# A four-layer transformer kernel: the last FFN block in halves, half of the values projected behind it, and queries and keys projected in turn

**Profile.** One profiled execution on the slowest core, in us unless ns is written; L12 is line 12 of the kernel. 1 busy time (PEld: TensorE's weight loads), 2 busy tenths in 40 slices (PEclk: granted clock), 3 DMA queues, 4 the chain that ended last, 5 costly groups with the idle time before them and its releaser, 6 DMA issues. The chain is left out here.

```text
span 808.0 us, 9797 instructions; the slowest of 8 cores (795.6 to 808.0 us)
## 1 busy us (share of the span) xinstructions
PE 684.0 (85%) x3662; PEld 564.7 (70%) x3662; DVE 560.8 (69%) x752; ACT 456.6 (57%) x554; POOL 354.5 (44%) x247
## 2 busy tenths in 40 slices
PE   0449959899999999999999967779916999997695
PEld 0338748788888888888888857768805887766684
DVE  2587576499999999889897855947623355457656
ACT  1445556499998998899897504223200543463331
POOL 3258006877777888777665606600000442220110
PEclk9969969999999999999999987889968899999699
DMA  7985123357767767667767322353579451044321
GB/s 208 308 255 164 53 78 105 104 160 206 190 191 192 198 187 194 183 181 204 190 190 177 96 104 92 120 193 110 203 184 258 118 137 36 2 150 134 138 77 52
DMA packets 41170, 123.63 MB, mean 153 GB/s; under 512 B 5249, under 2 KB 10657, under 8 KB 39586
## 3 DMA queue, kind: packets, MB, share of 16 engines
q1 hardware_dynamic: 40482, 120.87, 53.0%
q10 hardware_dynamic: 640, 2.13, 1.0%
HBM read 115.61 MB, written 7.34 MB: 152 GB/s over the span
## 5 line engine op out<-in xcount | busy, mean ns | idle before, releaser
L704 PE MATMUL ffn_ps<-xT,nf_w 128*128 128x512 f32 x1032 | 237.0, 392 | 7.2 <-PEq L337 5.0
L704 PEld LDWEIGHTS ffn_ps<-xT,nf_w 128*128 128x128 f32 x1032 | 195.1, 189 | 48.9 <-issue 8.2
L293 POOL TENSOR_TENSOR nf_w<-stage,nf_w 128x1024 fp32r<-128x1024 f32 x65 | 156.5, 2408 | 5.2
L291 POOL CAST nf_w<-stage 128x1024 fp32r<-128x1024 f32 x65 | 67.6, 1040 | 125.5 <-DVE stage L284 71.6
L721 PE MATMUL ffn_ps<-ffn_inter,nf_w 128*128 128x512 f32 x528 | 120.3, 390 | 0.0
L263 ACT ACTIVATE ffn_ramps<-nf_code 128x1024 f32<-128x1024 int32 x118 | 115.5, 1012 | 0.0
L721 PEld LDWEIGHTS ffn_ps<-ffn_inter,nf_w 128*128 128x128 f32 x528 | 99.0, 188 | 20.8 <-POOL ffn_inter L677 0.3
L272 DVE SCALAR_TENSOR_TENSOR ffn_ramps<-nf_below,ffn_ramps 128x1024 f32<-128x1024 f32 x59 | 72.4, 1226 | 26.5 <-ACT ffn_ramps L263 26.3
L1290 PE MATMUL l_ps<-xT,wide 128*128 128x256 f32 (+1 forms) x384 | 75.3, 363 | 14.1 <-DVE wide L1109 14.1
L263 ACT ACTIVATE stage<-nf_code 128x1024 f32<-128x1024 int32 x65 | 68.5, 1053 | 28.5 <-DMA nf_code<-in_codes 20.3
L1290 PEld LDWEIGHTS l_ps<-xT,wide 128*128 128x128 f32 x384 | 66.1, 214 | 23.1 <-issue 9.4
(11 more groups left out here) (145 smaller groups left out, 890.4 us busy)
## 6 DMA issues: line engine op xcount, KB each, us to landing
nf_code<-in_codes SPq DMA_DIRECT2D x65, 512.0 KB, 5.2
nf_scale<-in_scales SPq DMA_DIRECT2D x130, 256.0 KB, 4.3
stage<-in_qkv_w SPq DMA_DIRECT2D x10, 1024.0 KB, 7.6
l_k<-between_k SPq DMA_DIRECT2D x24, 256.0 KB, 6.7
l_m_raw<-in_attn_mask SPq DMA_DIRECT2D x8, 512.0 KB, 13.8
l_w_raw<-in_attn_w SPq DMA_DIRECT2D x8, 512.0 KB, 11.0
between_k<-o_rows SPq DMA_DIRECT2D x16, 256.0 KB
stage<-in_o_w SPq DMA_DIRECT2D x8, 512.0 KB, 3.4
```

Source lines behind the costliest of these rows:

```text
L291: self.nc.gpsimd.tensor_copy(slot[:, HI, :], self.value(u)).then_inc(self.w_hi, 1)
L293: self.nc.gpsimd.tensor_tensor(slot[:, LO, :], self.value(u), slot[:, HI, :].bitcast(F32), ALU.subtract).then_inc(self.w_lo, 1)
L704: mm = nc.tensor.matmul(ps[:, m, :], w[:, u % weights.W_SLOTS, wa, kt * P:(kt + 1) * P], xT[:, wb, kt, :], start=(kt == 0 and (wa, wb) == ...
```

**Starting point.**

- median of 3 runs: 808.85 us (808.47 to 887.23)
- the profiled execution's own time, its span: 809.69 us, 808.0 us
- spans of the eight cores: 795.6 to 808.0 us
- granted TensorE clock, mean of each core: 0.932 to 0.947
- TensorE matmul busy (PE): 684.0 us, 85%
- VectorE busy (DVE): 560.8 us, 69%
- ScalarE busy (ACT): 456.6 us, 57%
- GpSimd busy (POOL): 354.5 us, 44%
- low part of 1024 columns of a weight unit, on VectorE; on GpSimd: 1.24 us in the chain; 2.39 us mean
- DMA: 123.63 MB, mean 153 GB/s

**Task.**

```python
x = layernorm(x + einsum('bsk,nk->bsn', x, weight * block_mask))          # masked linear
gate, up = x @ Wg.T, x @ Wu.T                                              # Wg, Wu, Wd from 4-bit codes and scales
x = layernorm(x + (silu(gate) * up) @ Wd.T)                                # FFN, inner width 2752
q, k, v = x @ wq, x @ wk, x @ wv                                           # 32 heads of 32
q, k = rotary(q), rotary(k)
p = softmax(causal(q @ k.T / sqrt(32)))
x = layernorm(x + (p @ v) @ wo)                                            # attention
w = softmax(experts((x @ Wq.T) * (x @ Wk.T)) / sqrt(32))
x = layernorm(x + x @ W.T + b + low_rank(x, A, Bm, w))                     # eight low-rank experts
```

**Modification.** The last block (j = 7) of the down projection is computed in two halves of 256 tokens, and the turns, sums and the LayerNorm behind it go by those halves, tiles 0 and 1 first. All eight value blocks of the first two value units are projected in the FFN's block, between and behind the turns of the tiles; the weight units are reordered to two value units, then query and key units in turn, then the other two value units, and the first four are loaded in the FFN's block. GpSimd makes all low parts of these units, where VectorE made ten of twelve. Rows of the stored queries and keys are laid out so that four heads of a row are contiguous, and the groups are read back between the projections; scores and maxima of heads 0 to 6 stand inside the projections of units 5 to 7. The remaining eight value blocks are cut into 24 pieces, 5 of them before the loop over the heads, 19 in it. The first pieces of the output weight, and the output products, start some heads earlier. TensorE gets 10 matmuls whose results nobody reads ahead of the first turn of a normalized tile, and 28 behind the output projection, where it waits for the LayerNorm.

```diff
                 for u in range(EARLY + 1, UNITS):
                     weights.load(sp, u)
-                sp.wait_ge(weights.w_lo, UNITS)
-                sp.dma_start(stage[:].rearrange("p (u n) -> p u n", u=2), next_weight[0:2].rearrange("u p n -> p u n")).then_inc(staged, 16)
-                sp.wait_ge(staged, 16)
+                for u in range(2):
+                    sp.wait_ge(weights.w_lo, UNITS - 1 + u)
+                    units.load(sp, u)
+                for u in range(2, 4):
+                    units.load(sp, u)
...
+                    a.copy(values[:, t, g * OWN:(g + 1) * OWN], ps[:, m % 2, 0:OWN]).then_inc(value_taken, 1)
+                act.wait_ge(tail_ready, 1)
+                a.copy(yT[:, LAST_J - 1, :], ps[:, 1, :]).then_inc(y_taken, 1)
+                act.wait_ge(weights.scaled, UNITS)
+                units.split_hi(act, 0)
+                take_last(0)
+                units.split_hi(act, 1)
+                ln.scalar(act, 0, 0, x1[:, 0, :])
+                take_last(1)
+                tile_hi(0)
+                tile_hi(1)
+                take_value(0)
+                ln.scalar(act, 1, 2, x1[:, 2, :])
+                take_value(1)
+                tile_hi(2)
+                take_value(2)
+                tile_hi(3)
+                for m in range(3, 6):
+                    take_value(m)
+                act.wait_ge(value_done, 6)
+                units.split_hi(act, 2)
+                for m in range(6, 8):
+                    take_value(m)
...
-                    v.tensor_tensor(r, bank(j), r, ALU.add).then_inc(added if j < KT - 1 else sum_ready, 1 if j < KT - 1 else TILES)
+                    v.tensor_tensor(r, bank(j), r, ALU.add).then_inc(added, 1)
+                def add_last(h):
+                    dve.wait_ge(y_turned, LAST_J + h + 1)
+                    r = x1[:, 2 * h:2 * h + 2, LAST_J * P:D]
+                    v.tensor_tensor(r, bank(LAST_J + h)[:, 2 * h:2 * h + 2, :], r, ALU.add).then_inc(sum_ready, 2)
+                def tile_lo(t):
+                    dve.wait_ge(x2_hi, t + 1)
+                    v.tensor_tensor(tile(LO, t), turned_tile(t), tile(HI, t).bitcast(F32), ALU.subtract).then_inc(x2_lo, 1)
...
                 ln.begin(0, *tiles)
-                for j in range(TURNED_EARLY, KT):
-                    add(j)
-                ln.vector(dve, 0, 0, *tiles, begun=True)
-                for t in range(2, TILES):
-                    ln.on_vector(dve, 0, t, tiles[t])
-                for n, t in turns:
-                    dve.wait_ge(x2_hi, n + 1)
-                    v.tensor_tensor(tile(LO, t), turned_tile(n), tile(HI, t).bitcast(F32), ALU.subtract).then_inc(x2_lo, 1)
+                add(LAST_J - 1)
+                add_last(0)
+                ln.vector(dve, 0, 0, *tiles[0:2], begun=True)
+                ln.on_vector(dve, 0, 1, tiles[1])
+                add_last(1)
+                tile_lo(0)
+                tile_lo(1)
+                ln.vector(dve, 1, 2, *tiles[2:4], begun=True)
+                ln.on_vector(dve, 1, 3, tiles[3])
+                tile_lo(2)
+                tile_lo(3)
...
                     weights.split(pool, u)
+                units.split_lo(pool, 0)
+                pool.wait_ge(tail_ready, 3)
+                units.split_lo(pool, 1)
+                units.split_lo(pool, 2)
...
-                    mm.then_inc(unit_done, 1)
-                    if u == UNITS - 3:
-                        pe.wait_ge(weights.scaled, UNITS)
-                        for j in range(TURNED_EARLY):
-                            turn(j)
-                turn(KT - 2)
-                turn(KT - 1)
-                for n, t in turns:
-                    if t >= 2:
-                        pe.wait_ge(ln.x_ready_v, t - 1)
+                    mm.then_inc(unit_done if u < turned_unit else tail_ready, 1)
+                def last_products(h, chunks):
+                    for c in chunks:
+                        u, k = divmod(LAST_J * CH + c, KT)
+                        u += UP_UNITS
+                        if h == 0 and k == 0:
+                            pe.wait_ge(weights.w_lo, u + 1)
+                        if c == 0:
+                            pe.wait_ge(y_taken, LAST_J - 1 + h)
+                        for wa, wb in PASSES:
+                            mm = nc.tensor.matmul(ps[:, h, 0:OWN], w[:, u % weights.W_SLOTS, wa, k * P:(k + 1) * P],
+                                                  inter[:, wb, c, h * OWN:(h + 1) * OWN], start=(c == 0 and (wa, wb) == PASSES[0]),
+                                                  stop=(c == CH - 1 and (wa, wb) == PASSES[-1]))
+                    return mm
+                def turn_last(h):
+                    pe.wait_ge(y_taken, LAST_J + 1 + h)
+                    pe.wait_ge(added, LAST_J + h - TURNED_EARLY + 1)
+                    for t in range(2 * h, 2 * h + 2):
+                        m = nc.tensor.transpose(bank(LAST_J + h)[:, t, :], yT[:, LAST_J, t * P:(t + 1) * P], ident[:])
+                    m.then_inc(y_turned, 1)
+                def turn_tile(t):
+                    pe.wait_ge(ln.x_ready_v if t % 2 else ln.x_ready, t // 2 + 1)
+                    if t == 3:
+                        pe.wait_ge(x2_lo, 1)
+                    for kt in range(KT):
+                        m = nc.tensor.transpose(turned_tile(t)[:, kt, :], x1[:, t, kt * P:(kt + 1) * P], ident[:])
+                    m.then_inc(x2_turned, 1)
+                def value(m):
+                    g, t = EARLY_VALUES[m]
+                    if m < 2:
+                        pe.wait_ge(units.lo, 2 * m + 2)
                     else:
-                        pe.wait_ge(ln.x_ready, t + 1)
-                    if n >= 3:
-                        pe.wait_ge(x2_lo, n - 2)
+                        pe.wait_ge(value_taken, m - 1)
+                    pe.wait_ge(x2_lo, t + 1)
                     for kt in range(KT):
-                        m = nc.tensor.transpose(turned_tile(n)[:, kt, :], x1[:, t, kt * P:(kt + 1) * P], ident[:])
-                    m.then_inc(x2_turned, 1)
+                        for wa, wb in PASSES:
+                            mm = nc.tensor.matmul(ps[:, m % 2, 0:OWN], xT[:, wa, kt, t * P:(t + 1) * P],
+                                                  units.w[:, g, wb, kt].rearrange("p a i -> p (a i)"),
+                                                  start=(kt == 0 and (wa, wb) == PASSES[0]),
+                                                  stop=(kt == KT - 1 and (wa, wb) == PASSES[-1]))
+                    mm.then_inc(value_done, 1)
+                in_first = KT - split_k
+                last_products(0, range(in_first))
+                pe.wait_ge(weights.scaled, UNITS)
+                for j in range(TURNED_EARLY):
+                    turn(j)
+                last_products(0, range(in_first, in_first + KT))
+                turn(LAST_J - 1)
+                last_products(0, range(in_first + KT, CH)).then_inc(tail_ready, 1)
+                last_products(1, range(4))
+                turn_last(0)
+                last_products(1, range(4, CH)).then_inc(tail_ready, 1)
+                turn_last(1)
+                for _ in range(10):
+                    nc.tensor.matmul(ps[:, 0, :], xT[:, HI, 1, 0:P], xT[:, HI, 0, :], start=True, stop=True)
+                turn_tile(0)
+                turn_tile(1)
+                value(0)
+                value(1)
+                turn_tile(2)
+                value(2)
+                turn_tile(3)
+                for m in range(3, 8):
+                    value(m)
...
+    def __init__(self, nc, ctx, stage, wide, source):
+        sem = lambda name: ctx.enter_context(nc.semaphore(f"unit_{name}"))
+        self.nc, self.source = nc, source
+        self.raw = stage[:].rearrange("p (s n) -> p s n", s=2)
+        self.w = wide[:].rearrange("p (s c k a i) -> p s c k a i", s=2, c=2, k=KT, a=2)
+        self.loaded = [sem(f"loaded{s}") for s in range(2)]
+        self.hi, self.lo, self.used = sem("hi"), sem("lo"), sem("used")
+    def raw_half(self, u, half):
+        return self.raw[:, (u + 1) % 2, half * KT * P:(half + 1) * KT * P]
+    def w_half(self, u, comp, half):
+        return self.w[:, u % 2, comp, half * KT // 2:(half + 1) * KT // 2].rearrange("p k a i -> p (k a i)")
+    def load(self, sp, u):
+        if u >= 2:
+            sp.wait_ge(self.lo, 2 * (u - 1))
+        sp.dma_start(self.raw[:, (u + 1) % 2, :], self.source[u]).then_inc(self.loaded[u % 2], 16)
+    def split_hi(self, act, u):
+        act.wait_ge(self.loaded[u % 2], 16 * (u // 2 + 1))
+        if u >= 4:
+            act.wait_ge(self.used, u - 3)
+        for half in range(2):
+            self.nc.scalar.copy(self.w_half(u, HI, half), self.raw_half(u, half)).then_inc(self.hi, 1)
+    def split_lo(self, pool, u):
+        for half in range(2):
+            pool.wait_ge(self.hi, 2 * u + half + 1)
+            self.nc.gpsimd.tensor_tensor(self.w_half(u, LO, half), self.raw_half(u, half),
```

(203 more changed lines are left out.)

175 lines of the change are left out of this document (81 added, 94 removed).

**Outcome.** The kernel now needs 3.5% less time.

The changed kernel takes 0.9651 of the time of before (95% interval 0.9623 to 0.9679), which is 780.4 us against 808.66, or 28 us less. The profiled execution took 779.77 us; its slowest core, core 3, spans 778.0 us.

What follows compares the result with a forecast made beforehand. TensorE was taken to bound the kernel over most of its span, but not where the change acts, where it waits. 808.9 - 35 + 3 + 2 - 4 = 775 us, set to 773 for the alternation, range 757 to 788.

Steps and rivals of the forecast that it cites:

- About 52 us are waits or a low clock in this stretch, 17 will remain, so 35 are gained: LayerNorm wait to second scores of head 0: 7.3 us plus about 45 waiting or low clock; other work fills 35.
- 6 us before the first value: Wait expected to remain ahead of the first early value block, 6 of the remaining 17 us.
- 4 at the join of the blocks: Wait expected to remain where the blocks join, 4 of the remaining 17 us.
- 4 for the row of maxima that comes by DMA: Wait expected to remain before the first head, for the row of maxima placed by DMA, 4 us.
- 3 between scores and maxima: Wait expected to remain between scores and their maxima, 3 of the remaining 17 us.
- feared late units: Projections: loads queued and GpSimd's halves late, each of eight waits 5.2 us; 42 us return, about 815; slower 0.03.
- Larger packets of the read-back and the 28 matmuls whose results nobody reads, behind the output projection, give back 4: Larger read-back packets, and 28 matmuls holding the clock up behind the output projection, may give back 4 us.
- All 38 added matmuls lie in waits: The 38 added matmuls were all claimed to lie in waits; no time was charged for them.
- Alternation evens out the loads: Projections: the alternation also evens out the loads, moving the forecast from 775 to 773 us.
- The loop over the heads, 3 us lost: 126 value matmuls leaving the loop take 15 us from it; 3 taken off where TensorE does not bound it.
- the last block by halves, 1 to 2 us: Last block by halves has twice the matmuls and costs 1 to 2 us.

**Why the prediction was right on the whole, and where it missed.**

The forecast was 773 us with a range of 757 to 788, faster by over 2%. Measured were 780.4 us, 28 us less than before: the mechanism was right for the bulk of the gain, and several smaller terms were not.

**The main cause.** TensorE's waits between the last FFN block and the first head's second scores fell from 45.1 to 17.6 us, 27.5 us, with no product removed. The largest part is that queries and keys are read back, and the first scores and maxima taken, beneath the projections: with both put behind all projections again the kernel took 795.4 us, 15.0 more. The next are the early value blocks in the wait for the second half's LayerNorm: started only behind the turns (transpositions on TensorE) of all four tiles they left a wait of 8.0 us and cost 6.6. Both undone together cost 22.4 us of the 28, about the sum of the two, so they act apart. The clock gave some us more: the 384 query and key matmuls took 75.3 us before, with granted clocks of 0.69 to 0.83 from 480 to 540 us, and 70.8 after, with 1.00 there.

**"About 52 us are waits or a low clock in this stretch, 17 will remain, so 35 are gained": right in sum.** The stretch runs from the wait for the FFN's LayerNorm to the second scores of the first head. On the slowest cores the FFN's tail gained 9.5 us and the projections with their join to the heads 27.1, together 36.6, once the moved value matmuls are taken out at 0.120 us. The waits expected to remain, 17 us, were 17.6 on the slowest core, but in other places, so that the two agree is partly luck. Forecast were 6 us before the first value, 4 at the join of the blocks, 4 for the row of maxima that comes by DMA, and 3 between scores and maxima. The trace has 2.5 us in the FFN's tail, 0.8 at the join, none for that row ahead of head 0, 7.9 between scores and maxima, and 6.4 for the read-back, which had no term.

**The term that was missing: what GpSimd's low parts do to VectorE.** The prediction named GpSimd's halves only as slow, 2.4 us against 1.2, and feared late units. Units were never late: no wait of TensorE for them stands on the slowest core, and 0.2 us on one other. What it missed is that VectorE's operations with both inputs in SBUF stood still meanwhile. The last two sums and the two low-part subtractions of a key unit's rotation, 2.8 us of work, took 9.2 us beside GpSimd's subtractions, the keys were stored 6.3 us later, and TensorE waited 6.4 us for them (0 to 4.5 us on the other cores). With the low parts back on VectorE the kernel took 770.9 us, 9.5 us less, though VectorE then had 2.4 us more work per unit: the read-back wait vanished and the longest wait between scores and maxima fell from 6.1 to 3.1 us. So GpSimd's low parts are a part of the change that loses. The Trainium skill states this in "SBUF — State Buffer", section "SBUF: two separate sides": VectorE and GpSimd have one pair of ports in common, held for a whole instruction, and a VectorE operation with two SBUF inputs needs it when GpSimd's reads SBUF. The trace agrees: with a GpSimd subtraction running, the rotation's multiplications, which read one input from PSUM, kept their 0.41 us, and the two sums behind them, both inputs in SBUF, went from 0.89 to 3.18 us for two.

**"Larger packets of the read-back and the 28 matmuls whose results nobody reads, behind the output projection, give back 4": wrong.** The stretch behind the last output matmul went from 76.1 to 77.4 us. The 28 matmuls lay in a wait for a LayerNorm, which stayed as long; without them the 48 expert matmuls behind took 9.77 us instead of 9.48, and the stretch to the end was 63.4 us against 63.5, since up to 745 us VectorE's LayerNorm, its low parts and the loads of weights set it, and behind that TensorE ran at a granted clock of 1.00 in both. The packets got fewer, 41,170 to 36,835, but the median time from issue to landing of a key load moved only from 6.7 to 6.6 us; the layout alone was not tried.

**"All 38 added matmuls lie in waits": wrong for ten of them.** The 10 ahead of the first turn of a normalized tile found that tile ready. With the 38 left out the first value matmul came 2.3 us sooner behind the last turn of the result, on every core, at the same granted clock of 1.00.

**"Alternation evens out the loads", another 2 us: shown only in small part.** Before, TensorE waited 14.1 us for weight units. In a kernel with the read-back behind all projections, four units loaded ahead in the FFN's block and the four query units in a row again, it waited 4.0 us for them, against 2.2 in the alternating order. So the order did not take most of the 14.1 us away; the early loads and splits are the likely cause, but they were not undone alone. That kernel took 9.5 us more than its alternating twin, since its wait for the read-back was 21.9 us instead of 13.0. Of the 9 us between the two waits, 5.8 came from VectorE operations that met GpSimd's work and 2.7 from a load that waits for all stores, so what the order itself is worth stays open.

**The loop over the heads, 3 us lost, and the last block by halves, 1 to 2 us: right.** The stretch of the heads got 13.1 us shorter, where the 132 value matmuls that left it were worth 15.8, so 2.7 us were lost; the forecast counted 126 of them. The down projection took 1.5 us longer, from 122.2 to 123.7.

**The sum.** 36.6 gained against 35, 2.7 and 1.5 lost as forecast; the 4 us behind the output projection and the 2 us of the alternation did not come (the stretch behind the heads lost 1.3), and 1.1 us lie in a later start of the down projection, which differs by several us from core to core in both kernels. That makes 30.0 us on the spans and 28 us in the timed runs, against 36.

**What to carry to other kernels.**

When a stage waits for a round trip or a LayerNorm, the work to put there is work that some later stage does anyway and that is bound by TensorE: the early values gave back 6.6 us of a wait of 8.0, and filling two different waits added up. Before an elementwise operation is moved from VectorE to GpSimd, look at what VectorE runs at that moment and at how many of its inputs lie in SBUF, not only at the two durations. Matmuls added to keep the clock up earn nothing where another engine's chain sets the end of the stretch, and they cost their own time where TensorE has work ready.

**What the runs showed of the hardware.**

A GpSimd operation on a single partition holds VectorE up too, to its end. In the kernel with the low parts on VectorE, this 1.89 us copy on GpSimd

```profile
588.62 1.89 POOL L1391 CAST l_k<-l_prob 1x2048 fp32r<-1x2048 f32 x1
```

fell together with two joins, which took 2.74 us instead of 1.42:

```profile
589.04 2.74 DVE L1256 TENSOR_TENSOR l_prob<-l_prob 128x512 f32<-128x512 f32 x2
```

That is what a start at 590.5 us, the end of the copy, gives for the first of them. A memset on GpSimd, which reads nothing from SBUF, did not do this. In the changed kernel this one ran beside two low parts that kept their 0.89 us:

```profile
542.88 1.81 POOL L1382 MEMSET l_k<- 2x2048 f32 x1
```

```profile
542.69 0.89 DVE L1260 TENSOR_TENSOR o_rows<-l_prob,o_rows 128x256 fp32r<-128x256 f32 x2
```

The loss was nearly one-sided: GpSimd's subtractions of 1024 columns rose only from 2.39 to 2.51 us in the mean, while single VectorE operations went from 0.7 to 2.9 us. But it went by which operation was first. With the read-back behind all projections, VectorE's second low part had just begun when a copy on GpSimd started; the low parts kept their 1.42 us, and the copy took 2.42 us instead of 1.89:

```profile
588.20 1.42 DVE L1260 TENSOR_TENSOR o_rows<-l_prob,o_rows 128x512 fp32r<-128x512 f32 x2
588.95 2.42 POOL L1377 CAST l_k<-l_prob 1x2048 fp32r<-1x2048 f32 x1
```
